# Two of the eight banks of M evicted by ScalarE, with the coefficient as a scale by partition

### Which function is being tuned?

```python
q, k, v = silu(x @ Wq), silu(x @ Wk), silu(x @ Wv)      # 8 heads of 128
log_f = log_sigmoid(x @ Wf1 @ Wf2)
beta  = 2 * sigmoid(x @ Wbeta)
k  = k / sqrt(sum(k*k) + eps);  k_ = -beta * k
# two steps for every token, interleaved:
#   first:  g = log_f, a = k_*exp(log_f), b = k, and no k, v, q
#   second: g = 0,     a = k_,            b = k, k, v, q
def step(S, (g, a, b, k, v, q)):
    bS = b @ S
    S  = exp(g) * S + outer(a, bS) + outer(k, v)
    return S, q @ S
y = rmsnorm(o * sigmoid(x @ Wog1 @ Wog2)) * norm_w
x = x + y @ Wo
x = x + relu(layernorm(x) @ w1 + b1) @ w2 + b2
```

### What was edited?

VectorE's eviction of M leaves out the first two of the eight banks. ScalarE evicts these two, each in four activations of one unit (128 x 128) with the function Copy and the unit's coefficient as a scale by partition. In ScalarE's program they stand after the evictions of U2 and before those of q. The waits are the same as VectorE's: for the coefficients, for the bank, and for the last reader of the old M. The count that frees a bank is raised by the last of its four activations.

```diff
             def dve_M(e, n):
                 sb_, sn = USE["cs", n]
                 e.wait_ge(bank_read[sb_], sn)
-                for i in range(8):
+                for i in range(2, 8):
                     b, f = USE["M", n, i]
                     e.wait_ge(bank_full[b], f)
                     if n:
...
+            def act_M(e, n, i):
+
+                sb_, sn = USE["cs", n]
+                e.wait_ge(bank_read[sb_], sn)
+                b, f = USE["M", n, i]
+                e.wait_ge(bank_full[b], f)
+                if n:
+                    zb, zn = USE["Z2", n - 1, i // 2]
+                    e.wait_ge(bank_full[zb], zn)
+                for j in range(4):
+                    u = 4 * i + j
+                    cj = 32 * (n % 3) + u
+                    t = e.activation(M3[:, u, :], PS[b][:, j * 128:(j + 1) * 128],
+                                     AF.Copy, scale=cc[:, cj:cj + 1])
+                t.then_inc(bank_read[b], 1)
...
                     if vm:
                         for hp in range(4):
                             act_merge(e, m, "U2", hp)
+                    if vn:
+                        act_M(e, n, 0)
+                        act_M(e, n, 1)
                     if vd:
                         for hp in range(3):
                             act_q(e, d, hp)
```

### What does the profiler show before the change?

How to read it: one execution, slowest core, us unless ns; L and a number is a source line. 1 busy time by engine, 2 the same in 40 slices (tenths; PEclk the granted TensorE clock), 3 DMA queues, 4 the chain that set the end, 5 groups by cost and what they waited for, 6 DMA issues and landing times.

```text
span 2720.9 us, 53082 instructions; the slowest of 8 cores (2701.1 to 2720.9 us)
## 1 busy us (share of the span) xinstructions
PE 2028.4 (75%) x17733; PEld 1405.5 (52%) x17733; DVE 1434.8 (53%) x2645; ACT 1153.6 (42%) x2179; POOL 574.6 (21%) x403
## 2 busy tenths in 40 slices
PE   3537735677266787677667755539999999999999
PEld 2325514456154465455445534336667766677665
DVE  1577856878478888888888887301111111111110
ACT  1336624556165565566556555312223322233222
POOL 2203303223031232123123321221111211112100
PEclk8768867788687888788788867669999999999999
DMA  9533394334942432332332300461112111121100
GB/s 193 160 109 117 117 133 132 116 129 121 135 137 101 156 112 98 119 132 102 125 133 102 117 16 24 133 224 47 47 47 93 48 47 47 55 86 47 48 16 32
DMA packets 60452, 269.13 MB, mean 99 GB/s; under 512 B 10113, under 2 KB 10401, under 8 KB 51874
## 3 DMA queue, kind: packets, MB, share of 16 engines
q1 hardware_dynamic: 53122, 241.60, 25.9%
q0 software_dynamic: 7072, 24.13, 7.1%
HBM read 239.52 MB, written 58.72 MB: 110 GB/s over the span
## 4 chain that ended last, share of the span: by engine, by line
PE 54%; DVE 20%; issue 10%; DMA 5%; ACT 4%; another core or an unknown queue 4%; DVEq 1%; SPq 0%; ACTq 0%; POOL 0%; POOLq 0%
PE PB L1595 16%; PE PB L1581 16%; PE PB L276 6%; PE PB L315 4%; DVE tmp L680 3%; DVE Tl L682 3%; DMA W_bf<-wbf_w 2%; DVE lam L714 2%; DVE Bt L639 2%; PE PB L435 1%; PE PB L240 1%; PE PB L419 1%; DVE qd L641 1%; PE PB L401 1%
## 5 line engine op out<-in xcount | busy, mean ns | idle before, releaser
L1479 ACT ACTIVATE hfm<-PB,b1c 128x256 bf16<-128x256 f32 x512 | 242.3, 474 | 635.9 <-PE PB L1581 635.4
L1581 PE MATMUL PB<-lnTB,W_bf 128*128 128x256 bf16 x4096 | 459.1, 274 | 44.4 <-ACT hfm L1479 43.4
L1581 PEld LDWEIGHTS PB<-lnTB,W_bf 128*128 128x128 bf16 x4096 | 401.5, 98 | 95.9 <-issue 44.9
L1595 PE MATMUL PB<-W_bf,hfm 128*128 128x512 bf16 x2048 | 444.6, 379 | 0.0
L1205 POOL TENSOR_TENSOR Kt<-k,E 128x1024 bf16<-128x1024 bf16 x64 | 135.9, 2123 | 997.8 <-ACT E L1004 997.8
L1595 PEld LDWEIGHTS PB<-W_bf,hfm 128*128 128x128 bf16 x2048 | 200.4, 98 | 238.2
L1526 DVE TENSOR_TENSOR xB<-PB,xB 128x512 f32<-128x512 f32 x64 | 44.2, 691 | 504.0 <-PE PB L1595 504.0
L276 PE MATMUL PB<-lnT,WA 128*128 128x256 bf16 x1024 | 164.4, 331 | 94.7 <-ACT W L1121 91.0
L1534 POOL TENSOR_TENSOR xB<-xB,xR 128x1024 f32<-128x1024 f32 x32 | 74.9, 2363 | 700.8 <-DMA xR<-x 700.8
L682 DVE TENSOR_TENSOR Tl<-Tl,tmp 128x31 f32<-128x31 f32 (+15 forms) x496 | 177.9, 359 | 52.7 <-DVE tmp L680 1.4
L680 DVE TENSOR_TENSOR tmp<-Tl,cTf 128x31 f32<-128x31 f32 (+15 forms) x496 | 172.5, 348 | 42.0 <-DVE cTf L666 0.2
(11 more groups left out here) (153 smaller groups left out, 3504.3 us busy)
## 6 DMA issues: line engine op xcount, KB each, us to landing
WA<-wbf_Wq SPq DMA_DIRECT2D x15, 2048.0 KB, 8.8
WA<-wbf_Wv SPq DMA_DIRECT2D x15, 2048.0 KB, 8.9
WB<-wbf_Wo SPq DMA_DIRECT2D x14, 2048.0 KB, 10.6
WB<-wbf_Wk SPq DMA_DIRECT2D x13, 2048.0 KB, 8.8
xs<-x SPq DMA_DIRECT2D x16, 1024.0 KB, 6.4
x2scratch<-W SPq DMA_DIRECT2D x64, 256.0 KB, 2.5
wbf_w<-w POOLq DMA_DIRECT2D x2, 8192.0 KB, 86.2
xB<-x2scratch SPq DMA_DIRECT2D x16, 1024.0 KB, 4.9
```

The lines of the kernel that those rows point to most:

```text
L1479: e.activation(hfm[:, hs * MACRO:(hs + 1) * MACRO], PS[UPB[i % 3]][:, 0:MACRO], AF.Relu, bias=b1c[:, hs:hs + 1]).then_inc(s_h, 1)
L1581: t = e.matmul(PS[UPB[i % 3]][:, 0:MACRO], W1[:, kk * FFN + hs * 128:kk * FFN + (hs + 1) * 128], lnTB[m % 2][:, kk * MACRO:(kk + 1) * MACR ...
L1595: t = e.matmul(PS[DNB[i]][:], hfm[:, hs * MACRO + s * 128:hs * MACRO + (s + 1) * 128], W2[:, hs * D + j * 512:hs * D + (j + 1) * 512], sta ...
```

### What were the times without the change?

| | |
|---|---|
| time, median of 3 runs | 2723.61 us (2716.11 to 2738.41) |
| profiled execution: its own time | 2722.42 us |
| its span, slowest core (core 2) | 2720.9 us |
| the eight cores | 2701.1 to 2720.9 us |
| mean granted TensorE clock, core 2 | 0.857 |
| TensorE busy | 2028.4 us (75%) |
| VectorE busy | 1434.8 us (53%) |
| ScalarE busy | 1153.6 us (42%) |
| GpSimd busy | 574.6 us (21%) |

### Faster or slower?

The kernel now needs 0.93% more time.

The changed kernel takes 2747.78 us (median of 8 runs) where the kernel before takes 2722.2 us (median of 8 runs). The ratio is 1.0093, with a 95% interval of 1.0075 to 1.0111: 0.9% slower, about 25 us. Some executions of most kernels here were disturbed, with the cores of one die at a lower granted clock; the medians include them, all ratios leave them out, and all rows are of undisturbed executions.

The account below looks back on a forecast made before the run. The prediction took ScalarE, holding TensorE back in each attention turn, as the bound: 15 x 2.56 = 38 us, lowered to about 33 us for turns waiting on VectorE or DMA, giving 2757 us, range 2735 to 2772 us.

Parts of the forecast that it names:

- the path through ScalarE: In the attention's turns, after U2's evictions: ScalarE, not VectorE, holds TensorE back through the three-bank ring; 2.56 us a turn added.
- The step that the delay passes on to W and the elimination: Behind q and gate: projections, R, k and W shift by the same 2.56 us; no slack of that size before VectorE's elimination.
- The price of the activations: Eight 128 x 128 activations on ScalarE ahead of q: 0.32 us each, 2.56 us a turn.
- 38 us: Full added delay over the fifteen turns that have both M and the gate: 15 x 2.56 us.
- VectorE's side: Two evictions of M removed, 1.2 us a turn; VectorE ends only about 0.3 us sooner, then waits for R anyway.
- the forecast's other outcome, 2706 us: At R: VectorE comes later than TensorE's projections free it, slack hides the delay, 18 us saved; no separate chance given.
- the 5 us taken off for turns that wait for something else: Some attention turns may wait for VectorE or DMA instead, so about 33 us was taken in place of 38.
- the class that was given 0.31: Whole kernel: time within 1% of the kernel before, chance 0.31.

### Why was the prediction right: the path through ScalarE, with two terms mis-sized?

**The main cause.** The change puts eight activations on ScalarE ahead of the evictions of q and of the gate, and TensorE waits for just these evictions, because the gate and the last q projection take the same three PSUM banks that q holds. In the changed kernel q's eviction starts 2.0 us later in each turn and TensorE's projections 1.6 us later ((27.8 - 5.1) / 14). With only ScalarE's eight activations added, writing a tile that nobody uses, and all eight banks of M still evicted by VectorE, the kernel took 2750.5 us, as slow as the changed one at 2747.78 us; the kernel before took 2722.2 us. (That is one undisturbed execution; by single undisturbed dies, the means were 2740.8, 2738.1 and 2710.3 us.) That shows the cause: ScalarE's time at that place, not the handing of PSUM banks from one engine to another. The chain of waits says the same: it now runs through ScalarE's eviction of M, the table load and q, to the projections and W.

**The step that the delay passes on to W and the elimination** held. Between the eviction of q and the projections 5.1 us in 14 turns, 0.36 us a turn, were absorbed: before, TensorE reached the gate late because it waited for VectorE's reads of M, and that wait now runs at the same time as ScalarE's.

**The price of the activations was too high.** The forecast took 0.32 us each, from the same form out of SBUF, 2.56 us a turn. Out of PSUM the eight last 2.14 us, 0.27 us each, and q is 2.0 us later. This and the 0.36 us are why 38 us was too much: 15 x 1.6 is 24 us.

**The clock was left out.** TensorE idles longer in the wait: it is busy for 2.98 of 5.50 us where it was busy for 2.85 of 3.70 us. The granted clock, 1.00 there before, falls to 0.85 and then 0.78, part of the time at 1.2 instead of 2.4 GHz. The projections that follow run slower: from them to the eviction of W it takes 120.9 instead of 109.1 us in 14 turns, +11.8 us. With the same matmuls of M repeated in that wait, so that TensorE was busy for 4.44 of 4.90 us, the clock stayed at 1.00 and the stretch fell to 108.2 us. The Trainium skill, "TensorE: Matmul & The Clock Gate", section "What's actually happening", says that "the default state is throttled, and activity releases the throttle"; these rows agree, 0.78 after the wait and 1.00 with the wait filled.

**What came back** was not foreseen either. Behind W the changed kernel is 7.9 us faster in 14 turns than the one before. 5.1 us of that lie in one stretch, from VectorE's eviction of Aq to ScalarE's of v: before, TensorE was at the lower clock there in 31 of 112 turns (14 on each of eight cores), which took 11.2 us each instead of 9.8 us; after, in 2 turns. The other 2.8 us stay unexplained. With the wait filled, the lower clock was gone between q and W, which gave back 12.7 us, but it came in 50 of 112 turns in the later stretch, and with some more idle time of TensorE this cost 10.0 us again. The whole kernel stayed at 1.0095 of the kernel before, against 1.0093 unfilled. So the fall of the clock behind the wait is real, but filling that one wait won nothing. Where the lower clock came between q and W in every turn, it came in 2 to 8 turns in the later stretch; where it came there in none, in 18 or 50. Why is open.

**VectorE's side was judged too low.** The forecast said that ScalarE, not VectorE, holds TensorE back at this place. Its rows are of one turn, and the turn is one of the 49 of 112 in which ScalarE did not wait at the gate (for over 0.15 us). In the trace before, TensorE waited for VectorE ahead of the last bank of M in all 112 turns, and in the other 63 ScalarE waited for TensorE at the gate. With VectorE's two evictions cut to one column each, and nothing added to ScalarE, neither wait was left and the kernel took 0.996 of the time before (0.9946 to 0.9974), 11 us less. 5.2 us of that is TensorE starting the projections sooner, because the last banks of M are given back sooner. In the changed kernel this gain is covered by ScalarE's delay of the same stretch: from q to the projections it takes 37.9 us in 14 turns, and 38.1 us with ScalarE's activations alone, without any relief of VectorE.

The forecast also said that VectorE would end M only 0.3 us sooner and would then wait for R anyway. It ends M 1.2 us sooner after the start of U2's eviction (6.1 instead of 7.3 us on average). Before the change it waited for TensorE's R in 5 of 112 turns, and came on average about 1 us after R's first bank was full. That is the slack on which the forecast's other outcome, 2706 us, rested: it was there, but it is smaller than ScalarE's delay, so that VectorE now waits for R in every turn, 2.6 us on average.

**The sum.** 33 us were forecast and 25 measured. +22.7 us by ScalarE, +11.8 us by the clock behind the wait and -7.9 us behind W make the 26.6 us by which the 14 turns grew, near the measured 25. That the forecast came as near as it did is in part luck: too high a price of the activations stood against a clock that was left out, and the 5 us taken off for turns that wait for something else were a round figure. The outcome held to be likeliest, slower by over 1% (0.65), was missed by a little: the 0.9% falls in the class that was given 0.31.

### What carries over to other kernels?

Before work is moved to an engine with a lower busy share, look at what that engine does at the place where the work is put: ScalarE was busy for 42% of the span, but at this place it was idle for only 0.3 us a turn and TensorE waited for it next, so 2.1 us of work cost 1.6 us a turn, more than the 1.2 us that VectorE saved. Read more than one turn before saying which engine holds back which: the turn read here was like 49 of 112 and unlike the other 63. Test the two halves of a move apart: the relief alone gave 11 us, the load alone cost about 31 us, and both together cost 25 us. A fall of TensorE's clock behind a wait was mended here by filling the wait, but measure the whole kernel, for the clock then fell at a later place in 50 of 112 turns instead of 2 and nothing was gained.

### What was not expected of the hardware?

An activation of 128 x 128 with a scale by partition, eight in a row, lasts 2.14 us out of PSUM, 0.27 us each, less than the 0.32 us of the same form out of SBUF in fours. A single one lasts 0.37 us, so neighbours overlap by about 0.12 us ((2.14 - 0.37) / 7 = 0.25 us from start to start). Out of SBUF a single one lasts 0.39 us, and it is (1.28 - 0.39) / 3 = 0.30 us from start to start. The Trainium skill, "ScalarE: Activation LUTs", section "What ACT_TABLE_LOAD costs", gives 186 ns + 0.833 ns an element, about 93 ns more for a scale by pointer, and an overlap of about 93 ns. By it I estimate 0.39 us for one and 0.29 us from start to start; the rows show 0.37 and 0.25 us out of PSUM, and 0.39 and 0.30 us out of SBUF.

The granted clock of TensorE fell in and behind the longer wait (in the turn shown busy for 2.98 of 5.50 us; clock 0.85, then 0.78), and not with the shorter one before the change (busy for 2.85 of 3.70 us; clock 1.00). Of 112 turns, the lower clock came between q and W in all with two banks on ScalarE, in 46 with one bank, in 5 with none, and in none when the wait was filled. From Aq to v, later in the same turns, it came in 2, 21, 31 and 50 of them.
